# Grouped convolution of k and v with pixel blocks as the stationary operand, read from copies in rows of 16 blocks; q read from such copies in runs of 256

## The diff under test

For k and v the pixel blocks become the stationary operand and the kernels the moving one: the result then has the pixels on the partitions, as `sum_kv` wants it, and the transposes and their copies go. One group of 512 columns becomes 4 units of 128 blocks, each with its own 12 matmuls of 128 columns. For this the stationary operand must be 128 contiguous columns, so every grid is first copied into `X[odd][kind]`, for dx = 0 and 1, with rows of 16 blocks (`rows_of_blocks`): 2 copies for each pair and kind, of 4 x 17 x 16 = 1088 elements a partition. ACT copies k, POOL v, DVE q, for the next head while the present one is computed. q is still convolved with the kernels stationary, but reads `X` in 2 runs of 256. TensorE now goes pair by pair: k, v, q, `sum_kv`. Grids are loaded two heads ahead, kernels one. The loop runs 15 times and the last two heads stand behind it. The pairs of PSUM banks are k 0 and 1, v 2 and 3, q 4 and 5, kv 6 and 7.

```diff
+            raw = view(P[odd][kind], 2 * m * 2 * GRID + dx, (GRID, 4), (GW, GW), (1, BLOCKS))
+            return view(X[odd][kind], (2 * m * 4 + dx) * SHIFTED, (2 * SHIFTED, 4), (BLOCKS, GW), (1, BLOCKS)), raw
...
         def heads(e, body):
-            with e.Fori(0, HEADS // 2) as hp:
+            with e.Fori(0, HEADS // 2 - 1) as hp:
                 for odd in range(2):
-                    body(e, hp, odd, 2 * hp + odd)
+                    body(e, hp, odd, 2 * hp + odd, True)
+            for odd in range(2):
+                body(e, HEADS // 2 - 1, odd, HEADS - 2 + odd, odd == 0)
...
+                def body(sp, odd, h, following=True, further=True):
+                    if following:
+                        for kind in KIND:
+                            load_kernels(1 - odd, h + 1, kind)
+                    if further:
+                        for kind in KIND:
+                            load_grids(odd, h + 2, kind)
                     store(odd, h)
...
+                    for m in range(PAIRS):
+                        for dx in range(2):
+                            dst, raw = rows_of_blocks("v", odd, m, dx)
+                            pool.tensor_copy(dst, raw).then_inc(dense["v"].sem, 1)
...
+                    for dx in range(2):
+                        dst, raw = rows_of_blocks("k", odd, m, dx)
+                        act.activation(dst, raw, ACT.Copy).then_inc(dense["k"].sem, 1)
...
+                    for m in range(PAIRS):
+                        split_k(m)
+                        split_v(m)
+                        split_q(m)
+                        if following:
+                            lay_dense(1 - odd, hp + odd, h - 1, m)
...
+                def lay_dense(odd, use, former, m):
+                    if m == 0:
+                        dve.wait_ge(p_in[odd]["q"].sem, p_in[odd]["q"].at(use, NB - 1))
+                        dve.wait_ge(full["q"].sem, full["q"].at(former, PAIRS - 1))
+                    for dx in range(2):
+                        dst, raw = rows_of_blocks("q", odd, m, dx)
+                        nc.vector.tensor_copy(dst, raw).then_inc(dense["q"].sem, 1)
...
+                        for u in range(4):
+                            img, s = u // 2, u % 2
+                            for i, (dy, dx) in enumerate(SHIFTS):
+                                x = [view(X[odd][kind], ((2 * (2 * m + img) + part) * 2 + dx) * SHIFTED
+                                          + (8 * s + dy) * BLOCKS, (1, 128)) for part in range(2)]
+                                ins = matmul_pairs(nc, ps(kind, m)[:, u * 128:(u + 1) * 128], x, kernels(kind, dy, dx),
+                                                   i == 0, i == 3)
+                        ins.then_inc(full[kind].sem, 1)
...
-                    for kind in "kv":
-                        for m in range(PAIRS):
-                            conv(kind, m)
                     for m in range(PAIRS):
-                        transpose("k", m)
-                        transpose("v", m)
-                        conv("q", m)
+                        conv_blocks("k", m)
+                        conv_blocks("v", m)
+                        conv_channels("q", m)
                         sum_kv(m)
```

More of the change, by code:

```diff
@@ L878, in phase_conv @@
     KIND = {"k": 0, "v": 1, "q": 2}
+    BLOCKS = S // BLK
+    SHIFTS = ((0, 0), (0, 1), (1, 0), (1, 1))
     with ExitStack() as st:
@@ L900, in phase_conv @@
-        p_in = [{k: signal(f"p_in_{k}{i}", loads, 16) for k in KIND} for i in range(2)]
+        SHIFTED = GW * BLOCKS
+        X = [{k: sb(f"X{k}{i}", [128, NB, 2, 2, SHIFTED], f16) for k in KIND} for i in range(2)]
+        p_in = [{k: signal(f"p_in_{k}{i}", NB, 16) for k in KIND} for i in range(2)]
+        w_in = [{k: signal(f"w_in_{k}{i}", BLK, 16) for k in KIND} for i in range(2)]
         q_stored = [signal(f"q_stored{i}", NB, 16) for i in range(2)]
-        zeroed = signal("zeroed", 2)
@@ L910, in bank_of @@
[L910 to L914, removed]
+        zeroed = signal("zeroed", 3)
+        gated = signal("gated", 1)
+        dense = {k: signal(f"{k}_dense", 2 * PAIRS) for k in KIND}
+        full = {k: signal(f"{k}_full", PAIRS) for k in KIND}
+        high = {k: signal(f"{k}_high", PAIRS) for k in KIND}
+        done = {k: signal(f"{k}_done", PAIRS) for k in KIND}
@@ L969, in _, with body @@
+                def body(pool, hp, odd, h, following):
+                    if following:
+                        lay_dense(1 - odd, hp + odd, h - 1, h + 1)
+                lay_dense(0, 0, -1, 0)
+                heads(pool, body)
             @block.scalar
             def _(act):
[L971 to L987, removed]
-                    for kind in "kv":
-                        for m in range(PAIRS):
-                            high(kind, m)
-                    for m in range(PAIRS):
[L993 to L996, removed]
@@ new lines, in body, with kernels, conv_blocks, conv_channels @@
+                def body(pe, hp, odd, h, following):
+                    def kernels(kind, dy, dx):
+                        return [view(W5[odd][kind], part * TW + (1 - dx) * (TW // 2) + (1 - dy) * 128, (1, 128))
+                                for part in range(2)]
+                    def conv_blocks(kind, m):
+                        if m == 0:
+                            pe.wait_ge(w_in[odd][kind].sem, w_in[odd][kind].at(hp, BLK - 1))
+                        pe.wait_ge(dense[kind].sem, dense[kind].at(h, 2 * m + 1))
+                        pe.wait_ge(done[kind].sem, done[kind].at(h, m - 2))
+                        for u in range(4):
+                            img, s = u // 2, u % 2
[5 more added lines that the diff above has]
+                        ins.then_inc(full[kind].sem, 1)
+                    def conv_channels(kind, m):
+                        if m == 0:
+                            pe.wait_ge(w_in[odd][kind].sem, w_in[odd][kind].at(hp, BLK - 1))
+                        pe.wait_ge(dense[kind].sem, dense[kind].at(h, 2 * m + 1))
+                        pe.wait_ge(done[kind].sem, done[kind].at(h, m - 2))
+                        for i, (dy, dx) in enumerate(SHIFTS):
+                            x = [view(X[odd][kind], ((2 * 2 * m + part) * 2 + dx) * SHIFTED + dy * BLOCKS,
+                                      (4 * SHIFTED, 2), (1, 256)) for part in range(2)]
+                            ins = matmul_pairs(nc, ps(kind, m)[:], kernels(kind, dy, dx), x, i == 0, i == 3)
+                        ins.then_inc(full[kind].sem, 1)
+                    def sum_kv(m):
+                        pe.wait_ge(done["k"].sem, done["k"].at(h, m))
+                        pe.wait_ge(done["v"].sem, done["v"].at(h, m))
+                        pe.wait_ge(kv_read.sem, kv_read.at(h, m - 2))
+                        pe.wait_ge(ms_done.sem, ms_done.at(h, m - 2))
+                        kv = ps("kv", m)
```

173 lines of the change are left out of this document (85 added, 88 removed).

## What the kernel has to compute

```python
qkv = _conv2d(x, w_qkv)
agg = _conv2d(qkv, w_dw, groups=3 * td, pad=SCALE // 2)     # 5 x 5, depthwise
agg = _conv2d(agg, w_pw, groups=3 * HEADS)                  # 8 x 8 for each of 96 groups
...
q = relu(q); k = relu(k); v = pad(v, last axis, constant 1)
kv = einsum('bgnd,bgne->bgde', k, v)                        # sum over the 4096 pixels n
out = einsum('bgnd,bgde->bgne', q, kv)
out = out[..., :-1] / (out[..., -1:] + EPS)
```

## The kernel as it stood

| what | value |
|---|---|
| median of 3 runs | 3477.22 us (3474.72 to 3482.58) |
| span of the profiled execution | 3504.9 us, 27.7 us over that median; its mean granted TensorE clock is 0.965 |
| TensorE busy | 3247.5 us, 93% of the span |
| VectorE, ScalarE, GpSimd busy | 1982.0, 1250.3 and 704.9 us |
| `phase_conv`, first to last matmul | 1355.8 to about 2618 us |

### One profiled run, no edit

The page is one execution under the profiler, slowest core; times in us unless marked ns, Lnnn a source line. Parts: engine busy times, 40 slices in busy tenths (PEclk is TensorE's granted clock), DMA queues, the critical chain, the costliest instruction groups (busy, mean ns, idle before and its releaser), DMA issues. The chain is left out here.

```text
span 3504.9 us, 64640 instructions
## 1 busy us (share of the span) xinstructions
PE 3247.5 (93%) x22288; PEld 1820.3 (52%) x22288; DVE 1982.0 (57%) x3683; ACT 1250.3 (36%) x2065; POOL 704.9 (20%) x592
## 2 busy tenths in 40 slices
PE   3888999899989997999999999999997899999999
PEld 1556655556656663555555555555544454545554
DVE  6766766666667653333333333333337877777873
ACT  3636465554647452222222222222222222222210
POOL 5122221313041211000000000000005444434340
PEclk8999999999999998999999999999996999999999
DMA  6888887888877876555455554555433343333331
GB/s 181 165 203 132 215 149 172 169 169 170 163 172 136 186 133 170 147 139 140 131 134 139 139 138 131 139 139 141 129 95 133 97 138 128 126 123 110 120 132 67
DMA packets 505726, 502.92 MB, mean 143 GB/s; under 512 B 32048, under 2 KB 412080, under 8 KB 505520
## 3 DMA queue, kind: packets, MB, share of 16 engines
q1 hardware_dynamic: 505520, 500.14, 58.7%
HBM read 277.06 MB, written 222.95 MB: 143 GB/s over the span
## 5 line engine op out<-in xcount | busy, mean ns | idle before, releaser
L1648 PE MATMUL bank<-o_XQ,o_w 128*128 128x512 f16 x2304 | 521.9, 385 | 9.0 <-issue 5.0
L1648 PEld LDWEIGHTS bank<-o_XQ,o_w 128*128 128x128 f16 x2304 | 226.2, 99 | 282.3 <-issue 20.8
L529 DVE TENSOR_TENSOR d_G<-bank,d_G 128x512 f16<-128x512 f32 x384 | 262.3, 686 | 171.3 <-ACT d_G L386 166.1
L116 PE MATMUL bank<-d_XH,d_wqh 128*128 128x512 f16 x768 | 300.7, 392 | 42.1 <-DVE d_G L529 24.1
L386 ACT ACTIVATE d_G<-bank 128x512 f16<-128x512 f32 x384 | 233.0, 609 | 218.6 <-PE bank L118 218.3
L117 PE MATMUL bank<-d_XH,d_wql 128*128 128x512 f16 x768 | 300.5, 391 | 0.0
L118 PE MATMUL bank<-d_XL,d_wqh 128*128 128x512 f16 x768 | 299.8, 390 | 0.0
L1261 POOL MEMSET o_XQ<- 128x8712 f16 x2 | 17.1, 8562 | 1277.1 <-issue 1277.1
L1013 DVE SCALAR_TENSOR_TENSOR c_k<-bank,c_k 128x512 f16<-128x512 f32 x128 | 88.6, 692 | 271.3 <-ACT c_k L986 271.3
L1009 DVE SCALAR_TENSOR_TENSOR c_Q<-bank,c_Q 128x512 f16<-128x512 f32 x128 | 88.5, 692 | 263.8 <-ACT c_Q L977 263.8
L334 POOL TENSOR_TENSOR d_qhl<-d_qf,d_qhl 128x512 f16<-128x512 f32 x128 | 145.5, 1159 | 454.0 <-ACT d_qhl L418 454.0
(11 more groups left out here) (179 smaller groups left out, 7077.9 us busy)
## 6 DMA issues: line engine op xcount, KB each, us to landing
grids<-d_G SPq DMA_DIRECT2D x96, 1156.0 KB, 16.8
c_Pk<-grids SPq DMA_DIRECT2D x256, 144.5 KB, 2.8
c_Pv<-grids SPq DMA_DIRECT2D x256, 144.5 KB, 2.8
c_Pq<-grids SPq DMA_DIRECT2D x256, 144.5 KB, 2.8
d_X<-xp SPq DMA_DIRECT2D x32, 1024.0 KB, 14.6
d_XR<-xp SPq DMA_DIRECT2D x64, 512.0 KB, 4.5
x1a<-d_XR SPq DMA_DIRECT2D x64, 512.0 KB, 5.5
qconv<-c_Q SPq DMA_DIRECT2D x256, 128.0 KB, 2.3
```

The costliest lines, as they stand in the source:

```text
L116: nc.tensor.matmul(out, wh, mh, start=start, stop=False)
L529: nc.vector.tensor_tensor(view(G[T % 3], off + PART, *dims), view(ps(("p", T, n)), 0, (256, 2), (16, 16), (1, 16)), view(G[T % 3], off, *d ...
L1648: ins = nc.tensor.matmul(ps(("c", i))[:], w1[:, tap * 2 + kt, mt * 128:(mt + 1) * 128], view(XQ[par], kt * PADW * PADW + (8 * n + tap // 3 ...
```

## On the chip

Run time went down by 3.0%.

The changed kernel takes 3375.4 us (median of 4 runs, 3373.2 to 3382.4) against 3479.9 us of the kernel before in the same group of runs (4 runs): a ratio of 0.9703, with a 95% interval of 0.9687 to 0.9719. The forecast was 3395 us, in a range of 3326 to 3436.

What follows compares the result with a forecast made beforehand. TensorE's instructions, one after the other, were taken to bound the convolution phase. Pitch -159, start +20 and branch +57 sum to -82 us, from 3477.2 to 3395 us; range 3326 to 3436, its own 3380 to 3432.

Steps and rivals of the forecast that it cites:

- Transposes, k and v, q: TensorE's convolution heads: transposes gone -114 us, k and v in 128-column matmuls -23, q read in 2 runs -22.
- Rival 3: k and v matmuls on TensorE: weight loads not hidden in long rows, slower, 3916 us at the whole 98 ns; chance 0.05.
- The branch: End of TensorE's loop body: instructions refetched at 14 branches, 2.36 us idle plus 1.7 lost to the clock each, +57 us.
- Rival 1: TensorE's loop: the body is kept in instruction memory, so the branch term falls away, 3338 us; chance 0.22.
- The start: Convolution phase's first head: TensorE waits for v, q and first low parts, +20 us, between 12 and 30.
- The copies: Grid copies by ACT, POOL and DVE for the next head: hidden beside TensorE's work, 0 us.
- rival 2: Grid copies in the heads: DVE or POOL is late as they hold each other up, 51 us, so 3446; chance 0.17.
- SP: SP's 44 transfers a head: 34.1 us, just ahead of TensorE's 34.4, 0 us, at worst some 0.5 a head.
- The sum: Whole kernel: -159 + 20 + 57 = -82 us, from the median of 3477.2 to 3395 us.
- the forecast's own range: Whole kernel: 3380 to 3432 us, with k and v's pitch, the start and the branch at their bounds; chance 0.55.

Runs made afterwards that it cites:

- ACT's stores: Changed kernel with its loop, the 8 stores of q of each head issued by ACT instead of SP: 3359.1 us, ratio 0.9694.
- 1723: Changed kernel with loop and q's stores on ACT, v convolved without its low x high product, 1723 instructions in TensorE's loop body: 3200.9 us.
- 1851: Changed kernel with loop and q's stores on ACT, v's low x high product left out in every second head, 1851 instructions: 3311.8 us.
- SP relieved: Changed kernel with TensorE's 32 heads written out and q's 8 stores a head issued by ACT instead of SP: 3310.3 us, ratio 0.9556.

## Review

### Why the prediction held, and where it did not

The cause was right: TensorE's pitch bounds the phase, and the loop's branch takes part of the gain back. Point by point:

- *Transposes, k and v, q: -114, -23, -22.* Measured in the pitch of each: k and v 55.8 ns, q 216, a head of 34.54 us, 4.9 less than before, -156 in all. Undoing q gave its 14 ns back (230). Rival 3, the weight load that shows, is out: it hides in 96 matmuls in a row as in 16. The Trainium skill (TensorE: Matmul & The Clock Gate, Back-to-back issue gap) has 81 ns for such a stream; the 55.8 ns measured here decide.
- *The branch: +57.* In the first profile 14 waits of 37 us in all and 17 us of lost clock, 54 together (14 x (73.0 - 2 x 34.54) = 55.2 from the passes); in the later one of the changed kernel 36 idle and 2 of clock (40 from the passes of 71.9). **The term is right in its idle part, and its clock part, 14 x 1.7 = 24 us, was taken for certain where it comes and goes**: behind 10, 9, 1 and, with ACT's stores, 0 of 14 branches, after nearly the same idle time. Writing the loop out and shortening the body each took the branch away, and lengthening that of the kernel before brought it there.
- *Why 1979 was too long.* The forecast only said that it is nearer to 2360 than to 1093. The Trainium skill (Runtime: NRT & Kernel Launch, Instruction fetch mechanics) has 2048 instructions in blocks of 256 for TensorE, the next one fetched ahead. The runs agree with a body that must leave one such block free: 1723 is kept (208 ns), 1851 is not (3.9 us), with nine packets a pass as 1979. That it is blocks, and not a number between the two, no run shows by itself. Rival 1 is out for this body. The 139 us that it promised the loopless kernel nearly got, but only with SP relieved as well (a phase of 1126.7 us, some 136 less than before).
- *The start: +20.* The waits came where forecast: v 7.8 us behind k (8.6 forecast), q 15.0 (15.3), `sum_kv` of the second pair 35.7 (35.7). The row of v's first matmul names v's kernels, but POOL's second copy ended last, at 1331.2 us, as forecast. What the sum did not have is that the granted clock stood at the 1.2 GHz level for 17.1 us of this stretch. TensorE's work ahead of each wait took longer by it and the waits became shorter, 14.5 us in all, about 5 less than the gaps in the forecast; only what ran slowly behind the last wait adds to the time. By what the phase has beyond its heads and branches the term is 20 to 21 us (1182.8 - 1105.3 - 55.2 = 22.3, less the 1.8 that the kernel before lost to the lower clock at its start).
- *The copies: 0.* Held. POOL's take 1.09 us, not 1.6, and DVE's 0.45, not 0.72; beside each other POOL's take about 1.32 and DVE's up to 1.34. Two pairs of DVE's copies (duration of both):

```profile
1361.87 0.82 DVE L1051 COPY c_Xq<-c_Pq 128x1088 f16<-128x1088 f16 x2
...
1381.37 2.47 DVE L1051 COPY c_Xq<-c_Pq 128x1088 f16<-128x1088 f16 x2
```

  So DVE and POOL do hold each other up, as rival 2 had it, but the longest pair of the run, 2.6 us, is under the 3.8 that were free. That rival is out.
- *SP: 0.* **This step was wrong and did not show.** The forecast took 34.1 us a head from one head of the kernel before and let SP "stay just ahead" of 34.4. With the transfers of the changed kernel a head takes SP 35.3 to 35.5 us: it is the slower of the two. (Why the same 44 transfers take 1.2 us or more longer to issue here is open.) It costs nothing in the changed kernel only because the branch makes TensorE's head 36.0 to 36.5 us. Two terms that the sum adds, the branch and SP, in truth cover each other, and whoever takes the branch away gets 36 us instead of 58. Relieving SP then gave 20.5 of the rest.
- *The sum.* -79.8 in the first profile and -96.9 in a later pair, against -82: the difference is the clock behind the branches. That the first profile met the forecast to 2 us is thus luck in part; the same kernel was 16 us shorter in the phase when the clock held. The lower end of the forecast's own range, 3380, follows from none of its terms: the start at 12 gives 3387, and the branch at 0 gives 3338. The medians fell by 104.5 us in the first group of runs, 93.5 and 100.4 in two of the later ones. The two phases whose code is the same are 4.2 and 6.6 us shorter in the two pairs of profiles from one chip. Where in them, and if by chance, is open; the 44 us between the first two profiles are no measure of it, since that one of the kernel before was 27.7 us over its median. In the first two groups the profiled execution of the changed kernel was also the longest of its runs (3382.4 and 3424.5 us) and had the lowest mean granted clock (0.962 and 0.959); that its shorter runs lost less behind the branches is likely but not shown, as none of them was profiled. Why the clock falls behind some branches and not behind others is open too; no run was aimed at it alone. The chip alone does not settle it: on one and the same chip it fell behind none with ACT's stores and behind 11 of 14 with q as before.

### What to carry to other kernels

Count the instructions of a loop's body, weight loads included, before cutting matmuls into smaller ones: here 960 pairs instead of 512 moved the body past what is kept, and each branch back cost 2.6 to 3.9 us, which writing the loop out (or a body of 1723) saves. When a bottleneck is taken away by a few per cent, take the time of the next queue from a head that is under the new load, and compare it with the new bound; two costs that hide each other show only when one is removed. And look at which of a wait's possible causes was really late: 12 waits named after ACT's copies were waits for instructions.

### What the runs showed of the hardware that was not expected

- A VectorE copy of 1088 float16 elements in SBUF takes 454 ns in the median (444 to 468 alone), and up to 1344 ns while GpSimd copies too (63 of the 256 copies of the first profile).
- A GpSimd copy of the same size takes 1093 ns, as long as ScalarE's (1102 ns), and up to 1402 ns while VectorE copies.
- A moving operand in 32 runs of 16 costs 230 ns for 512 columns, in 2 runs of 256 it costs 216.
- PE's idle time behind a branch whose target is fetched again is 2.0 to 3.4 us out of 3.5 to 4.7 on its sequencer, in the convolution phase of every kernel here that has such a branch; the granted clock fell to its lower level behind anything from none to 11 of 14 such branches.
